# Expert slots of 512 and of 256 rows in a top-2 mixture-of-experts block

## The chip, the core and the metric

The kernel runs on one core of one Trainium2 chip. The metric is the time of one execution on the device, in microseconds (us). The core has five engines that run side by side and meet only at semaphores: TensorE (PE in the profile), VectorE (DVE), ScalarE (ACT), GpSimd (POOL) and SyncE (SP), and sixteen DMA engines that move data between DRAM and the on-chip memories.

## What is computed

The input x is 32 batches of 256 tokens with 128 features, 8192 tokens in all. First an attention layer with 16 heads is added to it. Then comes the part that the change is about: each token is sent to two of eight experts.

```python
logits = xn @ Wg + bg
vals, idx = jax.lax.top_k(logits, K)              # K = 2 of E = 8
topk_w = jax.nn.softmax(vals, axis=-1)
...
    a = xf @ W1a_e + b1a_e                        # 128 -> 512
    b = xf @ W1b_e + b1b_e                        # 128 -> 512
    y = jax.nn.silu(a) * b @ W2_e + b2_e          # 512 -> 128
    return (acc + w_e[:, None] * y, None)
```

Two experts per token make 16384 rows of work. Counting the top-2 choices of the reference over the drawn input gives, for experts 0 to 7: 2319, 2138, 2051, 1958, 1688, 2118, 2319 and 1793 rows.

## The kernel before

The first block of the program does the attention and the routing for all tokens. GpSimd scatters the rows (128 features, the number of the result row and the gate) with indirect DMAs (line 477) into a DRAM buffer `xs_dram`, in which every expert has a region of its own. At the end VectorE makes small tables from the row counts (lines 836 to 859), SyncE fills up the tail of each expert's region with empty rows (lines 441 to 445), and the block closes at a barrier of all engines.

The second block walks through 39 slots (`SLOT_TILES`) of 512 rows (`CHUNK`): 32 full chunks and seven for rounding up. All 39 are always worked through, whatever the counts. With the counts above 5, 5, 5, 4, 4, 5, 5 and 4 slots, 37 in all, hold rows, and the last two hold empty rows only. The table `slot_tile` says where in DRAM a slot's rows are, `expert` which weights it takes, and `must_land` how far the scatters of earlier slots must have landed before this slot's may start. In iteration j the engines do this, in this order:

- TensorE (lines 1300 to 1338): `hidden(0)` of slot j, the transposes of slot j+1's rows (line 1321), `hidden(1)`, the output matmuls of slot j-1 (line 1332), `hidden(2)`, `hidden(3)`. A `hidden(c)` is six matmuls (line 1311) of 512 columns, and waits until `h_ready` says that VectorE has finished hidden part c-2.
- ScalarE: silu (line 1230) of part 0, the copy of the next slot's transposed rows (1241), silu of part 1, the weights of the next slot (1220), silu of part 2, the four gate scalings of slot j-1 (1235), silu of part 3.
- VectorE: the product for part 0 (line 1260), a wait on `y_scattered` for the scatters of slot j-3 and then the move of result rows and gates (1269, 1270), the low part of the next slot's rows (1273), three small copies, the product for part 1, the low part of the weights (1285), the bias on slot j-1's output (1291), the products for parts 2 and 3.
- GpSimd (lines 1186 to 1206): for slot j-1 it waits for `y_weighted`, then for `y_scattered` as far as `must_land` says, and issues four indirect DMAs (line 1196), 128 rows each, which add into the output in DRAM. If slot j-1 has the expert of slot j-2, no token can be in both, and only slot j-3 must have landed. If the expert changes, slot j-2 must have landed.
- SyncE loads the rows of a slot (line 1158) into one of two buffers.

The slots 2 to 37 run in a hardware loop of two slots a turn (`Fori`), the others are written out. An engine reads the expert numbers of a turn from memory into registers first (line 1123).

Of the kernel before, what the change touches and what calls it, by code (L numbers as in the profile page):

```python
# [15 lines left out]
def build_program(nc, x_in, wq_in, wk_in, wv_in, wo_in, const_f32, const_bf16, const_dense, const_masked, ln_w_in, wg_in, bg_in, w1a_in, b1_in,  # L16
                  w1b_in, w2_in, b2_in, route_f32, route_bf16, empty_in, result_rows_in, out):
    fp32 = mybir.dt.float32
# [7 lines left out]
    P = 128  # L26
# [13 lines left out]
    SLOT_TILES = 2 * TILES * P // CHUNK + E - 1  # L40
# [9 lines left out]
    with ctx:  # L50
# [26 lines left out]
        rc = sb("rc", [P, 2 * E + 2 * (SLOT_TILES + 3)], fp32)  # L77
        preference, region_starts, slot_numbers = rc[:, 0:E], rc[:, E:2 * E], rc[0:1, 2 * E:2 * E + SLOT_TILES + 3]
        landed_rows = rc[0:1, 2 * E + SLOT_TILES + 3:]
# [20 lines left out]
        with ExitStack() as part_a:  # L100
# [34 lines left out]
            count = sba("count", [P, E], fp32)  # L135
            icount = sba("icount", [P, 2, E], i32)
            tiles = sba("tiles", [P, E], fp32)
            ends = sba("ends", [P, 4, E], fp32)
            skip = sba("skip", [P, E], fp32)
            past = sba("past", [1, SLOT_TILES + 3, E], fp32)  # L140
            skips = sba("skips", [1, SLOT_TILES + 3, E], fp32)
# [426 lines left out]
            def _(dve):  # L568
# [279 lines left out]
                numbers = slot_numbers.unsqueeze(2).to_broadcast([1, n_, E])  # L848
                link(tt(past[:, :, :], numbers, ends[0:1, 3, :].unsqueeze(1).to_broadcast([1, n_, E]), ALU.is_ge))
                link(nc.vector.tensor_reduce(expert_f[:, :], past[:, :, 0:E - 1], AX.X, ALU.add))  # L850
                link(nc.vector.tensor_copy(expert[:, :], expert_f[:, :]))
                link(tt(skips[:, :, :], past[:, :, :], skip[0:1, :].unsqueeze(1).to_broadcast([1, n_, E]), ALU.mult))
                link(nc.vector.tensor_reduce(tile_f[:, 0, :], skips[:, :, :], AX.X, ALU.add))
                link(tt(tile_f[:, 1, :], tile_f[:, 0, :], slot_numbers, ALU.add))
                link(nc.vector.tensor_copy(slot_tile[:, :], tile_f[:, 1, :]))
# [3 lines left out]
                stt(must_land[:, :], same_expert[:, :], -64.0, landed_rows, ALU.mult, ALU.add).then_inc(order_known, 1)  # L859
# [217 lines left out]
        with ExitStack() as part_b:  # L1077
# [47 lines left out]

            def slot_schedule(eng, iteration, load=True):

                def step(j):
                    e = experts(eng, max(j - 1, -1), 3) if load else None
                    if load and j < 0:  # L1130
                        e = (None,) + e
                    iteration(j // 2, j % 2, e, nxt=j + 1 < SLOT_TILES, mid=0 <= j < SLOT_TILES, last=j >= 1)
                for j in range(-1, 2):
                    step(j)
                with eng.Fori(1, SLOT_TILES // 2, 1) as k:
                    e = experts(eng, 2 * k - 1, 4) if load else (0,) * 4
                    for s in range(2):
                        iteration(k, s, e[s:s + 3], nxt=True, mid=True, last=True)
                for j in range(SLOT_TILES - 1, SLOT_TILES + 1):
                    step(j)  # L1140
# [4 lines left out]
            def _(sp):  # L1145
                def tiles_of(first_tile, n):

                    return nc.values_load_multi_w_load_instructions(slot_tile[0:1, bass.ds(first_tile + 1, n)], [sp.engine],  # L1148
                                                                    min_val=0, max_val=E * REGION + EMPTY_TILES - 1)[1]

                def load(k, s, tile=None):
# [5 lines left out]
                    rows = xs_dram[bass.ds(tile * CHUNK, CHUNK), :].rearrange("(t p) r -> p t r", p=P)  # L1157
                    sp.dma_start(xg[:, s, :, :], rows).then_inc(xg_loaded[s], 16)
# [5 lines left out]
                load(0, 0, first_tiles[0])  # L1164
                load(0, 1, first_tiles[1])
# [3 lines left out]
                with sp.Fori(1, SLOT_TILES // 2, 1) as k:  # L1169
                    load(k, 0)  # L1170
                    load(k, 1)
                load(SLOT_TILES // 2, 0)


                sp.wait_ge(y_scattered[0], 64 * ((SLOT_TILES + 1) // 2))
                sp.wait_ge(y_scattered[1], 64 * (SLOT_TILES // 2))
# [4 lines left out]
            def _(pool):  # L1181
# [4 lines left out]
                def iteration(k, s):  # L1186
# [8 lines left out]
                    for t in range(4):  # L1195
# [6 lines left out]
                for j in range(1, 4):  # L1202
# [210 lines left out]
```

## Time and profile before

| | |
|---|---|
| median of 3 runs | 1055.18 us (1053.76 to 1056.98) |
| the profiled execution's own time | 1053.42 us |
| its span, first to last instruction | 1051.6 us |
| mean granted clock of TensorE | 0.955 of full speed |
| busy: PE, DVE, ACT, POOL | 88%, 68%, 51%, 40% of the span |

The span falls into the attention and routing, up to about 632 us; the tables, the last scatters, the fills and the barrier, up to the first row load at 653 us; and the 39 slots with their scatters up to the end. Busy shares over the whole span mix these, so the stretches have to be read one by one. "Idle before" names what ended an engine's wait; it is inferred, and where two semaphores are waited for, only the later one counts.

### The profile page before, as it was taken

The numbers are of one execution on the slowest core, as the hardware profiler recorded it, in microseconds if no ns is written. First come the engines' busy times: TensorE is split into PE (matmuls) and PEld (weight loads), VectorE is DVE, ScalarE is ACT, GpSimd is POOL, SyncE is SP. The second block draws the span as 40 slices with busy tenths as digits, with TensorE's granted clock in tenths as the row PEclk, the third lists the DMA queues.
The fourth block names the chain that finished last, engine by engine and source line by source line (L and its number), as shares of the span: only waits on it lengthen the run. The fifth ranks groups of instructions, "written<-read, shape, count | busy, mean of one in ns | idle before, by whom it ended". The sixth has DMA issues, their size and how long they took to land. (4 is left out here: it accounts for less than half of the span.)

```text
span 1051.6 us, 25638 instructions
## 1 busy us (share of the span) xinstructions
PE 930.4 (88%) x7172; PEld 723.0 (69%) x7237; DVE 712.4 (68%) x2036; ACT 531.3 (51%) x1066; POOL 422.6 (40%) x372
## 2 busy tenths in 40 slices
PE   2689999999999999999799830899999999999994
PEld 1456666766666666666566620788888888888883
DVE  4656878888888888888587642566665665666651
ACT  2255555555555555555355500555565556555651
POOL 3000131243124322431232234166666666666666
PEclk9889999999999999999899955899999999999998
DMA  7757654555555555555655244343334343333330
GB/s 177 167 151 196 187 164 145 169 172 155 151 165 171 159 153 163 166 161 153 186 159 163 89 134 149 122 59 56 46 50 58 49 56 48 51 52 49 51 38 6
DMA packets 118995, 126.12 MB, mean 120 GB/s; under 512 B 18580, under 2 KB 89620, under 8 KB 118548
## 3 DMA queue, kind: packets, MB, share of 16 engines
q1 hardware_dynamic: 92392, 108.51, 36.5%
q0 software_dynamic: 26560, 17.09, 11.6%
q8 instruction: 21, 0.34, 0.1%
q14 instruction: 22, 0.18, 0.1%
HBM read 78.06 MB, written 52.72 MB: 124 GB/s over the span
## 5 line engine op out<-in xcount | busy, mean ns | idle before, releaser
L1196 POOL DMA_INDIRECT out_dram<-ys,result_now x156 | 247.9, 1589 | 154.1 <-DMA out_dram<-ys,result_now 60.8
L607 DVE TENSOR_REDUCE negmax<-sc 128x2 f32<-128x512 f32 (+1 forms) x384 | 245.9, 682 | 54.5 <-PE sc L908 50.9
L514 ACT ACTIVATE pk<-sc 128x512 f32<-128x512 f32 x384 | 209.0, 599 | 66.2 <-PE sc L908 61.0
L1311 PE MATMUL ab_ps<-xhl,w_now 128*128 128x512 f32 x936 | 237.6, 403 | 2.9 <-DVE w_now L1285 2.8
L1311 PEld LDWEIGHTS ab_ps<-xhl,w_now 128*128 128x128 f32 x936 | 171.9, 191 | 37.5 <-DVE w_now L1285 3.2
L1260 DVE SCALAR_TENSOR_TENSOR hT<-ab_ps,bias_now,sa 128x512 f32<-128x512 f32 x156 | 117.0, 750 | 107.7 <-ACT sa L1230 74.2
L1230 ACT ACTIVATE sa<-ab_ps,bias_now 128x512 f32<-128x512 f32 x156 | 106.7, 684 | 153.1 <-PE ab_ps L1311 149.8
L908 PE MATMUL sc<-km,dense 128*128 128x512 f32 x384 | 144.7, 458 | 26.1 <-DMA dense<-roles 26.1
L452 POOL TENSOR_SCALAR var_eps<-mean_var 128x2 f32<-128x2 f32 x32 | 6.1, 191 | 357.3 <-DVE mean_var L578 357.3
L1332 PEld LDWEIGHTS y_psb<-w,hT 128*128 128x128 f32 x1248 | 145.4, 192 | 4.9 <-issue 1.8
L1332 PE MATMUL y_psb<-w,hT 128*128 x1248 | 145.8, 275 | 1.3 <-DVE hT L1260 1.3
L908 PE MATMUL sc<-qm,dense 128*128 128x512 f32 x384 | 144.7, 458 | 0.0
L477 POOL DMA_INDIRECT expert_inputs<-xrows,slot_now x112 | 108.9, 972 | 56.7 <-issue 29.9
L520 ACT COPY oT<-x 128x512 f32<-128x512 f32 x64 | 37.5, 585 | 145.4 <-PE x L921 129.1
L877 PE MATMUL sc<-cb 128*128 128x256 bf16 x512 | 99.5, 275 | 0.8 <-DVE negmax L607 0.8
L908 PEld LDWEIGHTS sc<-km,dense 128*128 128x128 f32 x384 | 63.4, 194 | 38.9 <-issue 21.7
L918 PE MATMUL x<-pk,va 128*32 128x256 f32 x1024 | 82.0, 393 | 0.0
L874 PE MATMUL sc<-cb 128*128 128x512 bf16 x192 | 63.9, 387 | 10.2 <-issue 7.5
L908 PEld LDWEIGHTS sc<-qm,dense 128*128 128x128 f32 x384 | 63.9, 193 | 11.1 <-issue 0.6
L877 PEld LDWEIGHTS sc<-cb 128*128 128x128 bf16 x512 | 44.8, 98 | 21.1 <-issue 14.8
L1220 ACT ACTIVATE w_now<-w,ln_w 128x1024 fp32r x39 | 44.5, 1141 | 24.7 <-issue 24.7
L1285 DVE SCALAR_TENSOR_TENSOR w_now<-w,ln_w,w_now 128x1024 fp32r<-128x1024 f32 x39 | 50.7, 1300 | 5.8 <-ACT w_now L1220 5.8
(132 smaller groups left out, 1149.6 us busy)
## 6 DMA issues: line engine op xcount, KB each, us to landing
dense<-roles SPq DMA_DIRECT2D x256, 96.0 KB
roles<-hi SPq DMA_DIRECT2D x64, 256.0 KB
km<-roles SPq DMA_DIRECT2D x128, 96.0 KB
qm<-roles SPq DMA_DIRECT2D x128, 96.0 KB
xg<-expert_inputs SPq DMA_DIRECT2D x39, 264.0 KB, 3.0
roles<-lo SPq DMA_DIRECT2D x32, 256.0 KB
out_dram<-xs SPq DMA_DIRECT2D x32, 128.0 KB, 2.9
w<-in_dram SPq DMA_DIRECT2D x16, 256.0 KB, 3.6
```

The costliest lines, as they stand in the source:

```text
L477: nc.gpsimd.indirect_dma_start(xs_dram, bass.IndirectOffsetOnAxis(slots[:, choice, t:t + 1], 0), rows[:, t, choice, :], None).then_inc(sca ...
L514: nc.scalar.activation(out.rearrange("p g q -> p (g q)"), bank2(u, b), ACT.Exp).then_inc(exp_ready, 1)
L607: reduce(dst, src, AX.X, ALU.max, negate=True).then_inc(max_ready, 1)
L874: nc.tensor.matmul(bank, ident_bf, pattern, start=True, stop=False, skip_group_check=True)
L877: nc.tensor.matmul(diag, ident_bf, pattern[:, 0:2 * P], start=True, stop=False, skip_group_check=True)
L908: nc.tensor.matmul(bank_of(u, b), dense[:, par, p, w, b if u == 0 else u - 1, block], moving, start=False, stop=True, skip_group_check=Tru ...
L918: nc.tensor.matmul(X[1][32 * head:32 * head + 32, c * S:(c + 1) * S], va[:, par, 0, first_head + head, :], pk0[:, p, c, head, :], start=Tr ...
L1196: nc.gpsimd.indirect_dma_start(out_rows, bass.IndirectOffsetOnAxis(result_now[:, o, t:t + 1], 0), ys[:, o, t, :], None, bounds_check=TILES ...
L1230: nc.scalar.activation(sa[:, c % 2, :], ab_ps[c % 2][0][:, :], ACT.Silu, bias=bias_now[:, s, c:c + 1]).then_inc(silu_ready, 1)
L1260: stt(hT[:, s, c, :], ab_ps[c % 2][1][:, :], bias_now[:, s, FC + c:FC + c + 1], sa[:, c % 2, :], ALU.add, ALU.mult).then_inc(h_ready, 1)
L1311: last_i = nc.tensor.matmul(ab_ps[c % 2][ab][:, :], w1_now[:, s, wpart, ab, c * P:(c + 1) * P], xhl[:, s, xpart, :], start=m == 0, stop=m ...
L1332: last_i = nc.tensor.matmul(y_psb[o][:, t * D:(t + 1) * D], hT[:, o, c, t * P:(t + 1) * P], w2[:, bass.ds(e[0] * F + c * D, D)], start=c = ...
```

## The change

There are still 39 slots, but the last seven of them, numbers 32 to 38, hold 256 rows (`HALF_CHUNK`). An expert's rows are counted in units of 256; two units make a pair, and an odd one is left over. The tables now go over sixteen lists, eight of pairs and eight of odd units: first all pairs by expert, then all odd units by expert. If there are more than 32 pairs, those beyond take two small slots each (`second_halves` marks the second). With the counts above there are 70 units: 33 pairs (5, 4, 4, 4, 3, 4, 5, 4) and four odd units, of experts 1, 2, 5 and 6. So slots 0 to 31 hold the first 32 pairs, slots 32 and 33 the halves of expert 7's last pair, slots 34 to 37 the odd units, and slot 38 is empty. In a small slot each matmul of `hidden`, each silu, product and copy of rows has half the width, and there are half as many transposes, output matmuls, gate scalings and indirect DMAs. The weights of a slot are made as before. The hardware loop covers slots 2 to 29; slots 30 to 38 and the last iteration are written out. The semaphore counts for the landed scatters come from tables and helper functions that know which slots are small.

The core of the diff (left out: the widths written `n[..] * P`, of which one of each kind stands here, and declarations):

```diff
-    SLOT_TILES = 2 * TILES * P // CHUNK + E - 1
+    PAIRS = 2 * TILES * P // CHUNK
+    SINGLES = E - 1
+    SLOT_TILES = PAIRS + SINGLES
+    HALF_CHUNK = CHUNK // 2
+    FIRST_SINGLE = 32
...
-                link(tt(count[:, :], next_rows[:, :], region_starts, ALU.subtract))
-                link(ts_(count[:, :], count[:, :], float(CHUNK - 1), None, ALU.add))
-                link(nc.vector.tensor_copy(icount[:, 0, :], count[:, :]))
-                link(ts_(icount[:, 1, :], icount[:, 0, :], CHUNK.bit_length() - 1, None, ALU.logical_shift_right))
-                link(nc.vector.tensor_copy(tiles[:, :], icount[:, 1, :]))
-                link(ts_(skip[:, :], tiles[:, :], -1.0, float(REGION), ALU.mult, ALU.add))
-                link(nc.vector.tensor_copy(ends[:, 0, :], tiles[:, :]))
-                for m, step in enumerate((1, 2, 4)):
+                link(stt(icount[:, 0, :], next_rows[0:1, :], float(HALF_CHUNK - 1), region_starts[0:1, :], ALU.add, ALU.subtract))
+                nc.vector.tensor_copy(position[:, :], slot_positions)
+                nc.vector.memset(offsets[:, 0:1], 0.0)
+                ts_(icount[:, 1, :], icount[:, 0, :], CHUNK.bit_length() - 1, None, ALU.logical_shift_right)
+                link(ts_(icount[:, 2, :], icount[:, 0, :], CHUNK.bit_length() - 2, None, ALU.logical_shift_right))
+                link(nc.vector.tensor_copy(units[:, :, :], icount[:, 1:3, :]))
+                pairs = units[:, 0, :]
+                nc.vector.tensor_copy(ends[:, 0, 0:E], pairs)
+                link(stt(ends[:, 0, E:2 * E], pairs, -2.0, units[:, 1, :], ALU.mult, ALU.add))
+                for m, step in enumerate((1, 2, 4, 8)):
                     nc.vector.tensor_copy(ends[:, m + 1, 0:step], ends[:, m, 0:step])
-                    link(tt(ends[:, m + 1, step:E], ends[:, m, step:E], ends[:, m, 0:E - step], ALU.add))
+                    link(tt(ends[:, m + 1, step:2 * E], ends[:, m, step:2 * E], ends[:, m, 0:2 * E - step], ALU.add))
...
+                singles = position[:, FIRST_SINGLE + 1:FIRST_SINGLE + 1 + SINGLES]
+                all_ends = ends[:, 4, :]
+                stt(offsets[:, 1:2 * E + 1], all_ends, -2.0, list_starts[:, 1:2 * E + 1], ALU.mult, ALU.add)
+                link(stt(singles, split_places, all_ends[:, E - 1:E], pair_places, ALU.subtract, ALU.max))
+                stt(offsets[:, E:2 * E], pairs, 2.0, offsets[:, E:2 * E], ALU.mult, ALU.add)
+                link(tt(singles, singles, plain_places, ALU.min))
...
+                tt(skip[:, :], offsets[:, 1:2 * E + 1], offsets[:, 0:2 * E], ALU.subtract)
+                link(tt(past[:, :, :], position[:, :].unsqueeze(2).to_broadcast([1, n_, 2 * E]), by_list(all_ends), ALU.is_ge))
+                tt(skips[:, :, :], past[:, :, :], by_list(skip[:, :]), ALU.mult)
+                link(tt(steps[:, :, :], past[:, :, :], by_list(expert_steps), ALU.mult))
+                nc.vector.tensor_reduce(tile_f[:, 0, :], skips[:, :, :], AX.X, ALU.add)
+                stt(second[:, :], past[:, :, E - 1], 1.0, second_halves, ALU.is_lt, ALU.mult)
+                link(nc.vector.tensor_reduce(expert_f[:, :], steps[:, :, :], AX.X, ALU.add))
+                nc.vector.tensor_copy(expert[:, :], expert_f[:, :])
+                link(stt(tile_f[:, 1, :], position[:, :], 2.0, tile_f[:, 0, :], ALU.mult, ALU.add))
+                link(tt(slot_tile[:, :], tile_f[:, 1, :], second[:, :], ALU.add))
                 nc.vector.tensor_copy(tail_row[:, :], next_rows[0:1, :]).then_inc(routed, 1)
...
-                stt(must_land[:, :], same_expert[:, :], -64.0, landed_rows, ALU.mult, ALU.add).then_inc(order_known, 1)
+                link(tt(dropped[:, :], same_expert[:, :], last_rows_landed, ALU.mult))
+                tt(must_land[:, :], landed_rows, dropped[:, :], ALU.subtract).then_inc(order_known, 1)
...
+            loops = [(a, b) for a, b in ((1, FIRST_SINGLE // 2 - 1), ((FIRST_SINGLE + SINGLES + 2) // 2, SLOT_TILES // 2)) if b > a]
...
-                    for t in range(4):
+                    for t in range(n):
                         nc.gpsimd.indirect_dma_start(
...
-                            nc.scalar.activation(sa[:, c % 2, :], ab_ps[c % 2][0][:, :], ACT.Silu,
+                            nc.scalar.activation(sa[:, c % 2, 0:n[1] * P], ab_ps[c % 2][0][:, 0:n[1] * P], ACT.Silu,
...
-                        wait(dve, y_scattered[o], 64 * (k if s else k - 1))
+                        wait(dve, y_scattered[o], landed_through(k, s, 3, late))
...
-                                last_i = nc.tensor.matmul(ab_ps[c % 2][ab][:, :], w1_now[:, s, wpart, ab, c * P:(c + 1) * P],
-                                                          xhl[:, s, xpart, :], start=m == 0, stop=m == 2)
+                                last_i = nc.tensor.matmul(ab_ps[c % 2][ab][:, 0:n[1] * P], w1_now[:, s, wpart, ab, c * P:(c + 1) * P],
+                                                          xhl[:, s, xpart, 0:n[1] * P], start=m == 0, stop=m == 2)
```

## Rows read from the trace of the kernel before

**Rows 1.** The page's first line.
```profile
span 1051.6 us, 25638 instructions
```

**Rows 2.** Windows: length, busy us of PE, PEld, DVE, ACT, POOL; clock; DMA, GB/s.
```profile
510.00:515.00 5.00, 0.65 (x3) 0.68 (x4) 1.91 (x6) 0.00 (x0) 0.00 (x0) 0.80 0.74 201
515.00:520.00 5.00, 5.00 (x24) 4.35 (x22) 2.88 (x10) 1.97 (x4) 0.00 (x0) 0.50 0.18 47
520.00:525.00 5.00, 4.84 (x44) 2.80 (x44) 2.50 (x9) 1.02 (x2) 0.00 (x0) 0.68 0.41 117
664.00:1020.00 356.00, 355.94 (x2227) 315.81 (x2226) 221.47 (x450) 200.40 (x370) 227.86 (x144) 1.00 0.36 50
```

**Rows 3.** The chain of waits in order of time, one slot: start us, length us.
```profile
676.73 4.14 PE ab_ps L1311 x18
680.87 0.44 PE xt_ps L1321 x4
...
682.70 3.57 PE y_psb L1332 x32
686.27 4.14 PE ab_ps L1311 x18
```

**Rows 4.** Groups of instructions, 640 to 1052 us: count, busy us, mean ns, idle.
```profile
L1311 PE MATMUL ab_ps<-xhl,w_now 128*128 128x512 f32 x936 | 237.6, 403 | 2.9 <-DVE w_now L1285 2.8
...
L1260 DVE SCALAR_TENSOR_TENSOR hT<-ab_ps,bias_now,sa 128x512 f32<-128x512 f32 x156 | 117.0, 750 | 107.7 <-ACT sa L1230 74.2 <-PE ab_ps L1311 33.5
L1230 ACT ACTIVATE sa<-ab_ps,bias_now 128x512 f32<-128x512 f32 x156 | 106.7, 684 | 153.1 <-PE ab_ps L1311 149.8
L1285 DVE SCALAR_TENSOR_TENSOR w_now<-w,ln_w,w_now 128x1024 fp32r<-128x1024 f32 x39 | 50.7, 1300 | 5.8 <-ACT w_now L1220 5.8
```

**Rows 5.** Timeline of POOL, first DMA of slots 2, 3, 5 and 31: start, length.
```profile
700.52 1.55 POOL L1196 DMA_INDIRECT out_dram<-ys,result_now  x1 [2.50 <-DMA out_dram<-ys,result_now]
...
708.92 1.55 POOL L1196 DMA_INDIRECT out_dram<-ys,result_now  x1 [0.75 <-issue]
...
728.01 1.55 POOL L1196 DMA_INDIRECT out_dram<-ys,result_now  x1 [2.04 <-DMA out_dram<-ys,result_now]
...
976.14 1.55 POOL L1196 DMA_INDIRECT out_dram<-ys,result_now  x1 [2.44 <-DMA out_dram<-ys,result_now]
```

**Rows 6.** The instructions of line 1196, the scatters, its last line.
```profile
DMA to landing us min/median/max: 2.7/3.2/4.4
```

**Rows 7.** Timeline near the end: gate scalings of slot 35, its scatter, the last scatter.
```profile
1012.07 1.27 ACT L1235 ACTIVATE ys<-ys,gate_now 128x128 f32<-128x128 f32 x4
...
1014.31 1.55 POOL L1196 DMA_INDIRECT out_dram<-ys,result_now  x1 [2.44 <-DMA out_dram<-ys,result_now]
...
1046.19 1.55 POOL L1196 DMA_INDIRECT out_dram<-ys,result_now  x1 [0.31 <-issue]
```

**Rows 8.** Timeline, 612 to 639 us: half-width operations, and three of the tables.
```profile
612.93 0.37 ACT L537 COPY onT<-x 128x256 f32<-128x256 f32 x1 [4.28 <-PE x L1027]
...
614.62 0.42 DVE L634 TENSOR_TENSOR xs<-x,xs 128x256 f32<-128x256 f32 x1 [1.13 <-PE x L1034]
...
632.62 0.17 DVE L836 TENSOR_TENSOR count<-next_rows,rc 128x8 f32<-128x8 f32 x1
...
635.29 0.50 DVE L849 TENSOR_TENSOR past<-rc,ends 1x336 f32<-1x336 f32 x1
...
638.22 0.16 DVE L856 CAST tail_row<-next_rows 1x8 int32<-1x8 f32 x1
```

**Rows 9.** The instructions of line 444, the fills: ns min/median/max, first and last start.
```profile
L444 SPq DMA_DIRECT2D expert_inputs<-in_dram x8: 517/517/675, 641.6 to 646.7; - x8
...
DMA to landing us min/median/max: 3.2/4.9/5.1
```

**Rows 10.** The instructions of line 100, the barrier after the first block.
```profile
L100 POOLq DRAIN x1: 14642/14642/14642, 636.6 to 636.6; - x1
```

**Rows 11.** The chain of waits, 630 to 655 us, SyncE at the first row load.
```profile
652.58 0.06 SPq L1158
```

More of the change, by code:

```diff
@@ L847, in _ @@
                 n_ = SLOT_TILES + 3
[L848 to L852, printed above, removed]
@@ L1124, in experts, with tiles_in, increments, landed_through @@
                                                                 min_val=0, max_val=E - 1)[1]
+            def tiles_in(j):
+                return 2 if FIRST_SINGLE <= j < FIRST_SINGLE + SINGLES else 4
+            def increments(j):
+                return sum(16 * tiles_in(m) for m in range(j % 2, j + 1, 2))
+            def landed_through(k, s, back, late):
+                if isinstance(k, int):
+                    return increments(2 * k + s - back)
+                full = k + (s - back + 2 * SLOT_TILES) // 2 - SLOT_TILES + 1
+                return 64 * full - (32 * ((SINGLES + (FIRST_SINGLE + s - back + 1) % 2) // 2) if late else 0)
+            loops = [(a, b) for a, b in ((1, FIRST_SINGLE // 2 - 1), ((FIRST_SINGLE + SINGLES + 2) // 2, SLOT_TILES // 2)) if b > a]
+            def passes(eng, first, step, loop_step):
+                j = first
+                for m, (start, stop) in enumerate(loops):
+                    while j < 2 * start:
+                        step(j)
+                        j += 1
+                    with eng.Fori(start, stop, 1) as k:
+                        loop_step(k, m > 0)
+                    j = 2 * stop
+                while j < SLOT_TILES + 1:
+                    step(j)
+                    j += 1
             def slot_schedule(eng, iteration, load=True):
@@ L1168, in _, with step, loop_step @@
                              .to_broadcast([P, E * D])).then_inc(w2_loaded, 16)
[L1169 to L1176, printed above, removed]
+                def step(j):
+                    if j < SLOT_TILES:
+                        load(j // 2, j % 2, tiles_in(j))
+                def loop_step(k, late):
+                    load(k, 0, 4)
+                    load(k, 1, 4)
+                passes(sp, 2, step, loop_step)
+                for m in (SLOT_TILES - 2, SLOT_TILES - 1):
+                    sp.wait_ge(y_scattered[m % 2], increments(m))
                 sp.wait_ge(x1_stored, 16 * NB)
@@ L1201, in _, with loop_step @@
                 pool.wait_ge(order_known, 1)
-                for j in range(1, 4):
-                    iteration(j // 2, j % 2)
-                with pool.Fori(2, SLOT_TILES // 2, 1) as k:
+                def loop_step(k, late):
                     for s in range(2):
-                        iteration(k, s)
-                for j in range(SLOT_TILES - 1, SLOT_TILES + 1):
-                    iteration(j // 2, j % 2)
+                        iteration(k, s, 4)
+                for j in (1, 2, 3):
+                    iteration(j // 2, j % 2, 4)
+                with pool.Fori(2, loops[0][1], 1) as k:
+                    loop_step(k, False)
+                j = 2 * loops[0][1]
+                for start, stop in loops[1:]:
+                    while j < 2 * start:
+                        iteration(j // 2, j % 2, tiles_in(j - 1))
+                        j += 1
+                    with pool.Fori(start, stop, 1) as k:
+                        loop_step(k, True)
+                    j = 2 * stop
+                while j < SLOT_TILES + 1:
+                    iteration(j // 2, j % 2, tiles_in(j - 1))
+                    j += 1
             @block_b.scalar
@@ L1213, in _, with iteration @@
                 act.wait_ge(experts_loaded, 16 * (2 * E + 1))
-                def iteration(k, s, e, nxt, mid, last):
+                def iteration(k, s, e, nxt, mid, last, n, late):
                     j = 2 * k + s
@@ L1251, in _, with iteration @@
                 dve.wait_ge(experts_loaded, 16 * (2 * E + 1))
[L1253 removed]
+                def iteration(k, s, e, nxt, mid, last, n, late):
                     j, o = 2 * k + s, 1 - s
@@ L1301, in _, with iteration @@
                 pe.wait_ge(routed, 1)
-                def iteration(k, s, e, nxt, mid, last):
+                def iteration(k, s, e, nxt, mid, last, n, late):
                     j, o = 2 * k + s, 1 - s
@@ L1329, in iteration @@
                         wait(pe, y_ready, j - 2)
-                        for t in range(4):
+                        for t in range(n[0]):
                             for c in range(FC):
@@ L1338, in _, with slot_constants, tiles_in, landed @@
                 slot_schedule(pe, iteration)
+def slot_constants(E, TILES):
+    pairs, singles, first = TILES // 2, E - 1, 32
+    def tiles_in(j):
+        return 2 if first <= j < first + singles else 4
+    def landed(j):
+        return sum(16 * tiles_in(m) for m in range(j % 2, j + 1, 2))
+    slots = range(-1, pairs + singles + 2)
+    positions = [float(j if j < first else j - singles) for j in slots]
+    landing = [float(max(landed(j - 1), 64)) if j > 0 else 64.0 for j in slots]
+    last_landing = [16.0 * tiles_in(j - 1) for j in slots]
+    halves = [float(first <= j < first + singles and (j - first) % 2) for j in slots]
+    split = [i + 2.0 * pairs for i in range(singles)]
+    pair = [float(pairs + i // 2) for i in range(singles)]
+    plain = [float(pairs + i) for i in range(singles)]
+    steps = [1.0] * (E - 1) + [1.0 - E] + [1.0] * (E - 1) + [0.0]
+    starts = [2.0 * 17 * (m % E) for m in range(2 * E)] + [2.0 * 17 * E]
+    return positions + landing + last_landing + halves + split + pair + plain + steps + starts
 def layout_constants():
```

88 lines of the change are left out of this document (47 added, 41 removed).

## Prediction, made before the changed kernel ran

> **What bounds the kernel now.** I read the windows by stage first, because busy shares over the whole span [rows 1] mix stages. From 664 to 1020 us TensorE is busy in 355.94 of 356.00 us at the full granted clock, while POOL is busy in 227.86, DVE in 221.47 and ACT in 200.40 [rows 2]. So the slots are bound by TensorE. The chain of waits, read next in order of time, shows one slot repeating: 686.27 - 676.73 = 9.54 us, made of 24 matmuls of 512 columns in `hidden` (18 take 4.14 us, 0.230 each, so 5.52), four transposes (0.44) and 32 output instructions (3.57) [rows 3]. The group of line 1311 agrees: 936 = 39 x 24, and 2.9 us idle in all [rows 4]. Third I read POOL's timeline, since it is the next engine: a slot's four scatters take 4 x 1.55 with 0.30 between them, 7.10 us [rows 5], and then it waits. That wait costs nothing now, because 7.10 and a landing fit under 9.54.
>
> The end matters too: after the last scatter is issued (1046.19 + 1.55 = 1047.74) the span ends at 1051.6, so 3.9 us of drain and barrier follow whatever comes last [rows 1, 7].
>
> **The change, part by part.**
>
> *TensorE in a small slot.* 24 matmuls of 256 columns at half of 0.230, 2.76 us; 16 output instructions at 3.57/32 = 0.112, 1.79; two transposes, 0.22. Sum 4.77 us, exactly half. That a matmul with its weight load can go at this pace is what the output instructions show: one every 0.112 us, each with a load of 128x128 weights [rows 3]. If the 256-column ones took 0.130 instead, a slot would be 5.1 us, still not the longest below.
>
> *DVE and ACT in a small slot.* The nearest half-width rows are 0.42 us on DVE (128x256, PSUM and SBUF in) and 0.37 on ACT [rows 8]. A full product takes 0.75 and a full silu 0.68 [rows 4]; with the 0.27 and 0.22 that half the columns save between the full- and half-width forms I take 0.48 and 0.47. The weights stay at 1.30 on DVE [rows 4]; gate scalings are half of 1.27, 0.64 [rows 7]. The small copies cost about 0.4 together, an estimate. DVE: 4 x 0.48 + 2 x 0.42 + 1.30 + 0.4 = 4.5 us. But the two engines alternate, and the closed ring is longer: bias on the output 0.42, gate scalings on ACT 0.64, silu of part 3 on ACT 0.47, then on DVE product 3 and product 0 (0.96), copies and low part of rows (0.8), product 1 (0.48), low part of weights (1.30), back to the next bias. Sum 5.07, with handovers about 5.2 us. So the small slots are no longer TensorE's; they would run at 5.2 by this ring.
>
> *POOL in a small slot: the term that decides.* Two scatters take 1.55 + 0.30 + 1.55 = 3.40 us. Where the expert changes, the previous slot must have landed first. That wait is hidden in the kernel before and shows bare in one place: slot 2's first scatter started 2.50 us after slot 1's last issue, released by a landing, and 1.15 us off the beat of 9.54 that slots 3 and 5 are on (708.92, 728.01). It agrees with the parts: 3.2 from issue to landing [rows 6], plus 0.97 from a released wait to the next scatter (1014.31 against 1012.07 + 1.27) [rows 7], less the 1.55 of the issue itself, 2.6. A changed expert after slot 4 shows at most 2.04 [rows 5]; there the beat decided, so it is the lower bound. Without a change of expert the gap is 0.75. A small slot with a new expert therefore occupies POOL for 3.40 + 2.50 = 5.90 us, more than 5.2 and 4.77. With these counts, slots 34, 35, 36, 37 and 38 all change the expert; slots 32 and 33 don't.
>
> Beside that rule of landings stands one of the Trainium skill, "DMA: Bandwidth & Descriptors", section "Anatomy of one DMA — SWDGE (gpsimd) path": the fixed part of such a DMA, about 2.0 us, is mostly the receipt of the write and doesn't shrink with the bytes. The trace agrees in kind, with 2.7 us as the shortest landing [rows 6], and it speaks against this change: half slots don't get half landings. By the page's fit (2.0 plus 65536 bytes at 436 GB/s, 2.15 us, an estimate from that page) the gap would be 1.05 us shorter and five of them 5 us less; the sum below goes by the trace.
>
> *The end of the kernel, walked through.* Before, slot 31's first scatter is at 976.14 and POOL has been free since 976.14 - 2.44 = 973.70 [rows 5]. After, iterations 31 and 32 are shorter (0.22 of transposes, then 1.60 of hidden parts and transposes ahead of slot 31's output, and about half a microsecond of silu), so its data is ready at about 973.8, and POOL, which needs its 0.75, starts at 974.45. It ends at 981.55. Slot 32: 982.3 to 985.7. Slot 33 could follow at 986.5, but here the ring of buffers bites once: in iteration 34 DVE waits for slot 31 to land, whose last issue was at 980.0, so 983.2; then its copies, product 1, weights and bias (3.0 us), the gate scalings (0.64) and 0.97 put slot 33 at 987.8. Slots 34 to 38 follow at 5.90 each: 38 starts at 987.8 + 5 x 5.90 = 1017.3 and ends at 1020.7. With 3.9 of drain the span would end at 1024.6. DVE's later waits for landings pass at the same 5.90 and leave 0.7 to the ring of 5.2, so they don't add.
>
> *The tables.* The chain from line 836 to the end of line 856 takes 638.38 - 632.62 = 5.76 us [rows 8]. A linked small operation costs about 0.21 there (0.17 and the handover), an unlinked one about 0.07, and the 336-element ones 0.50. With 16 lists they have 672 elements: 0.17 + 2 x 0.33 = 0.83 each. Counting the new chain up to `routed`: 12 small linked 2.5, 13 small unlinked 0.9, three large linked 2.6, two large unlinked 1.4, the last one 0.16, together 7.6; the same counting gives 5.2 for the old one, which took 5.76. So `routed` comes 2 to 2.7 us later, say 2.2. Who waits for it is SP: its registers, eight fills, then the wait for `tails_filled` before the first row load. The last fill is issued at 646.7 and lands about 4.9 later, at 651.6 [rows 9]; SP reaches the load at 652.58 [rows 11], held until then by the barrier, which POOL's drain ended at 636.6 + 14.6 = 651.2 [rows 10]. So 1.0 us of the 2.2 is covered and 1.2 is paid. Bounds: 0, if the later fills let POOL's scatters land sooner or the fills land in their shortest 3.2, and 2.7, with no cover.
>
> *Everything else* is costed at nothing: the larger constants load, under attention; the written-out iterations, whose register reads lie under queued TensorE work as those of iterations 38 do now; row loads of half size, early by two slots; `must_land` one operation later, long before POOL's first scatter.
>
> **Sum.** 1024.6 + 1.2 = 1025.8 against 1051.6: 25.8 us less. The profiled execution of 1053.42 would become 1027.6; it lies 1.8 below the median of the runs, so from 1055.18 I forecast 1029.4 us. Seven half slots by TensorE alone would be 7 x 4.77 = 33.4 less; POOL's landings, with the drain unchanged, keep some of that.
>
> **The rivals.**
>
> *A, landings don't bind.* If landing and release fit in 0.75 us, DVE's ring of 5.2 bounds: iteration 33 starts at 972.1, iteration 39 at 972.1 + 31.2 = 1003.3, slot 38's scatters at about 1007.5 to 1010.9, span 1014.8 + 1.2 = 1016: 35.6 less, 1019.6 us. Against it stand the 2.50 gap and the 3.2 landing. A gap of 2.04 to 2.1 instead of 2.50 is the mild form, 2 us less than the forecast.
>
> *B, the clock falls.* TensorE has some 3 us of idle in iteration 34 (its parts 0 to 2 done at 981.5, product 1 not before 984.5) and about 1.1 us in each slot after. In the rows a stretch with PE busy 0.65 of 5 us had its clock go from full to half (mean 0.80), and it was still at 0.50 and 0.68 in the next two while busy throughout: (0.50 + 0.32) x 5 = 4.1 us lost [rows 2]. One such fall gives about 1033.5. If it stayed at the lower level (1.2 GHz) for five slots, each would take 9.54 instead of 5.90, 18 us more: 1047.6. The skill's page "TensorE: Matmul & The Clock Gate", section "HAM oscillation — how this bites in real kernels", describes just this, bursts that start cold after each wait. No gap of the slot stage now is long enough to show it there.
>
> *C, slower.* The program has eight more written-out slots on each engine, fetched once each instead of looped. If instruction fetch stalled each by a price p, beyond the 1.1 us of slack, the whole gain goes at 25.8 / 8 = 3.2, plus 1.1, so 4.3 us per slot; at 5 us it is 1061. Against it: the loop-free iterations 0, 1, 38 and 39 lie inside stretches where line 1311 idles 2.9 us in all [rows 4].
>
> *D, the change does less than it says.* More pairs than 32 are split, so nothing is skipped, and 39 slots always run. If the small matmuls were bound by weight loads at their full 0.230 us, a small slot would take 7.5 us: six of them make 10 us more than the forecast, 1039. The 0.112 of the output instructions speaks against it.
>
> **How the numbers follow.** Forecast 65%, A with its mild form 11%, B 13% (nearly all one fall), D 5%, C 2%, and 4% for a start that pays over 3 us. The range takes in the bounds of the gap (2.04 to 3.0, -2 to +3), of the start (-1.2 to +1.5) and of one fall: 1022 to 1039. A difference under 0.3%, about 3 us, can't be told from none with this kernel. Faster 0.97, same 0.01, slower 0.02.
>
> **What the profile after would show.** Two scatters a slot from slot 32 on, first ones 5.9 us apart from slot 34 to 38, idle before them 2.5 us, released by a landing. TensorE idle 1 us and more in each small slot; its 256-column matmuls 0.115 apart. The first row load at about 654.3, SP waiting for the fills. I am wrong if the scatters of slots 34 to 38 are spaced 5.2 or less, if the idle before them ends on ACT, or if the clock shows less than 1.00 after 975 us.

## Result, and the profile after

Four runs gave a median of 1024.51 us (1020.64 to 1026.56) against 1054.75 for the kernel before beside them; the ratio is 0.9706 (0.9673 to 0.9739), 30.2 us less. Measured twice more, beside its experiments, it gave 0.977 (0.9748 to 0.9792) and 0.9741 (0.9712 to 0.9771), medians 24.4 and 28.0 us less; the three gains average 27.6. The forecast was 25.8 us less, 1029.4 us in a range of 1022 to 1039, so the measured median lies 4.9 us below the forecast and near the lower end of the range. The profiled execution took 1023.83 us.

```profile
span 1021.7 us, 25287 instructions
```

The profiles differ also in the stage ahead of the tables, where the change does no more than load somewhat larger constants: the tables started at 632.62 and 634.39 us in two profiles of the kernel before, and at 630.19, 629.61 and 631.78 in three of the changed one. Five profiles don't show whether these 3 us are scatter or a side effect of the change; the changed kernel with only its register reads moved (below) had them start at 634.27. So the profiles are compared from the start of the tables on (differences of starts in the timelines, in us):

```
                           before   before(2)  after   after(2)  after(3)
tables' start to row load   20.50    21.16     21.72    21.77     21.82
row load to slot 0 scatter  27.21    27.08     26.70    26.57     26.80
slot 0 to slot 30 scatter  286.26   286.26    285.84   285.82    285.86
slot 30 scatter to the end  85.01    85.01     57.25    57.13     57.34
sum                        418.98   419.51    391.51   391.29    391.82
```

The means of the sums are 27.7 us apart. The last row alone is 27.8 less. The tables cost 0.9 (1.2 between the first two profiles), and the two rows between them give the same 0.9 back.

**The small slots.** POOL's timeline, the first scatters of slots 32 to 38 (answering to [rows 5]), and the second one of slot 38:

```profile
980.10 1.55 POOL L1256 DMA_INDIRECT out_dram<-ys,result_now  x1 [0.31 <-issue]
...
986.09 1.55 POOL L1256 DMA_INDIRECT out_dram<-ys,result_now  x1 [2.59 <-DMA out_dram<-ys,result_now]
...
992.57 1.55 POOL L1256 DMA_INDIRECT out_dram<-ys,result_now  x1 [3.08 <-ACT ys L1307]
...
998.54 1.55 POOL L1256 DMA_INDIRECT out_dram<-ys,result_now  x1 [2.57 <-ACT ys L1307]
...
1004.49 1.55 POOL L1256 DMA_INDIRECT out_dram<-ys,result_now  x1 [2.55 <-ACT ys L1307]
...
1010.15 1.55 POOL L1256 DMA_INDIRECT out_dram<-ys,result_now  x1 [2.26 <-DMA out_dram<-ys,result_now]
...
1015.54 1.55 POOL L1256 DMA_INDIRECT out_dram<-ys,result_now  x1 [1.99 <-DMA out_dram<-ys,result_now]
1017.39 1.55 POOL L1256 DMA_INDIRECT out_dram<-ys,result_now  x1 [0.30 <-issue]
```

From slot 33 to 38 they are 6.48, 5.97, 5.95, 5.66 and 5.39 us apart, where 5.90 each was forecast: 29.45 against 29.5 in sum. But in slots 34 to 36 the idle ends on ACT, which does the gate scalings (line 1307), and not on a landing. The prediction had named that as a sign of being wrong: the number was right and its reason was not. After the last issue (1018.94) only 2.8 us follow, not 3.9 as before the change.

Why is ACT late? DVE's timeline shows products 3 and 0 (line 1333; a product is VectorE's work on one hidden part), one slot's last and the next slot's first:

```profile
997.98 0.48 DVE L1333 SCALAR_TENSOR_TENSOR hT<-ab_ps,bias_now,sa 128x256 f32<-128x256 f32 x1 [0.73 <-ACT sa L1302]
999.72 0.48 DVE L1333 SCALAR_TENSOR_TENSOR hT<-ab_ps,bias_now,sa 128x256 f32<-128x256 f32 x1 [1.25 <-ACT sa L1302]
```

Between them DVE is idle for 1.25 us, and for 1.25 to 1.28 in the slots from 33 to 36. Silu 0, which it is said to wait for, was done at 998.85 (its row starts at 998.38 and is 0.47 long). What fills the gap stands among the instructions of line 1151, 960 to 1010 us (ns min/median/max), DVE's reads of the next three expert numbers:

```profile
L1151 DVEq FUSED_REGOPS  x22: 183/190/190, 964.9 to 1009.9; - x22
L1151 DVEq SEQ_ASSERT  x21: 23/23/23, 965.1 to 1005.5; - x21
...
L1151 DVEq TENSOR_LOAD <-expert x8: 742/757/786, 964.1 to 1009.1; - x8
```

0.76 + 3 x (0.19 + 0.02) = 1.4 us a slot. The Trainium skill, "DMA: Bandwidth & Descriptors", section "Latency and other measured facts", gives such a load a floor of about 0.6 us. The trace has shorter ones: in the small slots the shortest on DVE is 0.742 us, but over the whole kernel it is 0.347. The sum above uses the measured 0.76.

**The tables.** The chain of waits, 630 to 700 us:

```profile
637.85 0.17 DVE tail_row L883
638.04 0.76 SPq L455
...
646.20 5.15 DMA expert_inputs<-in_dram
...
651.91 3.04 DMA xg<-expert_inputs
```

and of SyncE's waits and the barrier's instructions:

```profile
SPq L1215 <- DMA expert_inputs<-in_dram: 2.9, 1, 2.9
```
```profile
L110 POOLq DRAIN  x1: 12052/12052/12052, 634.1 to 634.1; - x1
```

The tables took 7.82 us instead of 5.76. The whole path to the first load now goes through tables, fills and their landing (646.20 + 5.15 = 651.35). The barrier no longer holds anything: GpSimd's drain ended at 646.2, before the change at 651.2 [rows 10].

**The clock.** Windows around iteration 34 (columns as in [rows 2]):

```profile
982.00:986.00 4.00, 2.02 (x12) 1.85 (x12) 3.27 (x9) 1.26 (x5) 1.50 (x1) 0.90 0.52 69
986.00:990.00 4.00, 4.00 (x27) 4.00 (x26) 2.43 (x10) 2.30 (x4) 3.10 (x2) 0.68 0.02 0
990.00:994.00 4.00, 3.88 (x34) 3.71 (x33) 1.95 (x5) 2.66 (x8) 1.43 (x1) 1.00 0.17 38
```

TensorE was busy in 2.02 of 4 us, behind the wait for slot 31's landing, and then its granted clock went down: 0.50 of full speed, the lower level of 1.2 GHz, from 986 to 988 us, and 1.00 again from 990 on. Slot 34 came 6.48 us after slot 33, slots 35 and 36 at 5.97 and 5.95: rival B's one fall happened and cost 0.5 us here, not 4.1.

### The profile page after: what moved, and what is told of

Read it like the earlier page. It is cut to its first block, busy times and chain, and to the rows that moved or that the text cites. A ratio compares the mean times of both kernels' runs of the same rounds, so it can differ in the third digit from the quotient of the medians.

```text
span 1021.7 us, 25287 instructions
## 1 busy us (share of the span) xinstructions
PE 909.6 (89%) x7110; PEld 697.8 (68%) x7111; DVE 701.2 (69%) x2047; ACT 520.1 (51%) x1052; POOL 402.4 (39%) x358
## 4 chain that ended last, share of the span: by engine, by line
PE 71%; issue 7%; DMA 7%; DVE 7%; POOL 3%; SPq 2%; ACT 2%; DVEq 1%; POOLq 0%; ACTq 0%
PE ab_ps L1385 18%; PE sc L936 12%; PE y_psb L1406 11%; PE x L946 5%; PE sc L902 5%; PE sc L905 4%; POOL expert_inputs L491 3%; PE x L949 2%; DMA dense<-roles 2%; PE x L1100 2%; PE x L1062 2%; DMA out_dram<-ys,result_now 2%; PE xt_ps L1395 2%; DVE negmax L621 2%; PE x L966 1%
## 5 line engine op out<-in xcount | busy, mean ns | idle before, releaser
L1256 POOL DMA_INDIRECT out_dram<-ys,result_now x142 | 227.2, 1600 | 149.1 <-DMA out_dram<-ys,result_now 57.9
L1385 PE MATMUL ab_ps<-xhl,w_now 128*128 128x512 f32 (+1 forms) x936 | 221.1, 384 | 8.2 <-DVE hT L1333 5.2
L1385 PEld LDWEIGHTS ab_ps<-xhl,w_now 128*128 128x128 f32 x936 | 163.3, 192 | 38.9 <-DVE w_now L1359 7.6
L1333 DVE SCALAR_TENSOR_TENSOR hT<-ab_ps,bias_now,sa 128x512 f32<-128x512 f32 (+1 forms) x156 | 109.3, 701 | 103.8 <-ACT sa L1302 75.3
L1302 ACT ACTIVATE sa<-ab_ps,bias_now 128x512 f32<-128x512 f32 (+1 forms) x156 | 100.8, 646 | 138.8 <-PE ab_ps L1385 135.9
L1406 PEld LDWEIGHTS y_psb<-w,hT 128*128 128x128 f32 x1136 | 132.7, 192 | 3.9 <-issue 1.3
L1406 PE MATMUL y_psb<-w,hT 128*128 x1136 | 133.5, 275 | 1.1 <-DVE hT L1333 1.1
L902 PE MATMUL sc<-cb 128*128 128x512 bf16 x256 | 77.8, 386 | 0.0
```

Of the source, the lines that this page charges most:

```text
L902: nc.tensor.matmul(bank, ident_bf, pattern, start=True, stop=False, skip_group_check=True)
L1256: nc.gpsimd.indirect_dma_start(out_rows, bass.IndirectOffsetOnAxis(result_now[:, o, t:t + 1], 0), ys[:, o, t, :], None, bounds_check=TILES ...
L1302: nc.scalar.activation(sa[:, c % 2, 0:n[1] * P], ab_ps[c % 2][0][:, 0:n[1] * P], ACT.Silu, bias=bias_now[:, s, c:c + 1]).then_inc(silu_rea ...
L1333: stt(hT[:, s, c, 0:w], ab_ps[c % 2][1][:, 0:w], bias_now[:, s, FC + c:FC + c + 1], sa[:, c % 2, 0:w], ALU.add, ALU.mult).then_inc(h_ready, 1)
L1385: last_i = nc.tensor.matmul(ab_ps[c % 2][ab][:, 0:n[1] * P], w1_now[:, s, wpart, ab, c * P:(c + 1) * P], xhl[:, s, xpart, 0:n[1] * P], sta ...
L1406: last_i = nc.tensor.matmul(y_psb[o][:, t * D:(t + 1) * D], hT[:, o, c, t * P:(t + 1) * P], w2[:, bass.ds(e[0] * F + c * D, D)], start=c = ...
```

## Experiments

Two theories stand against each other. L, the prediction's: landings of the previous slot's scatters set the pace of the small slots. R: a ring of DVE, ACT and TensorE sets it, and the register reads that each written-out slot makes lie on that ring. "Tail" below is the time from slot 30's first scatter to the end, 57.2 us in the changed kernel.

**Landings taken away.** The table is made to say that every slot has the expert of the one before, so that none waits for the previous slot's scatters, and to keep that free of races odd slots add into a buffer of their own. The output therefore lacks the sums of the odd slots; this kernel is there for its trace, of one execution:

```diff
+        other_rows = nc.dram_tensor("other_rows", [TILES * P, D], fp32, kind="Internal").ap()
-                            out_rows, bass.IndirectOffsetOnAxis(result_now
+                            other_rows if o else out_rows, bass.IndirectOffsetOnAxis(result_now
-                link(tt(same_expert[:, 1:n_], expert_f[:, 1:n_], expert_f[:, 0:n_ - 1], ALU.is_equal))
+                link(tt(same_expert[:, 1:n_], expert_f[:, 1:n_], expert_f[:, 1:n_], ALU.is_equal))
```

> The changed kernel, but the scatters of odd slots go to a DRAM buffer of their own, so the output lacks half of its sums, and a slot waits only for the slot two before it to land, never for the previous one (the buffer is filled with x first, a 4 MB copy under attention). Theory L (landings set the pace of the small slots, as predicted): the first scatters of slots 34 to 38 come 5.2 us apart instead of 5.4 to 6.5. Theory R (the ring of DVE, ACT and TensorE sets it, lengthened by the register reads of each written-out slot): slots 34 to 36 stay 5.95 apart and only the last two, now 5.66 and 5.39, can come to the ring's own end. The end of the span, counted from slot 30's first scatter, was 57.25 us; L gives 54, R gives 56.5 to 57.3.

POOL's timeline, slots 33 to 38:

```profile
993.55 1.55 POOL L1258 DMA_INDIRECT other_rows<-ys,result_now  x1 [2.43 <-DMA out_dram<-ys,result_now]
999.53 1.55 POOL L1258 DMA_INDIRECT out_dram<-ys,result_now  x1 [2.58 <-ACT ys L1309]
1005.48 1.55 POOL L1258 DMA_INDIRECT other_rows<-ys,result_now  x1 [2.55 <-ACT ys L1309]
1011.44 1.55 POOL L1258 DMA_INDIRECT out_dram<-ys,result_now  x1 [2.56 <-ACT ys L1309]
1016.56 1.55 POOL L1258 DMA_INDIRECT other_rows<-ys,result_now  x1 [1.72 <-DMA out_dram<-ys,result_now]
1020.96 1.55 POOL L1258 DMA_INDIRECT out_dram<-ys,result_now  x1 [1.00 <-DMA other_rows<-ys,result_now]
```

5.98, 5.95, 5.96, then 5.12 and 4.40. Without any wait for the previous slot the beat of 5.95 stays: L falls. Only the last two slots come earlier, by 0.54 and 0.99. Landings of the previous slot are worth 1.5 us in this kernel. For slots 37 and 38 the view still names a DMA, but that is its inference: their gate scalings ended 0.94 and 0.95 us before, as they did 0.96 before slots 34 and 35 of the changed kernel, whose idle the view puts down to ACT. The tail was 55.0, between the 54 of L and the 56.5 of R. Of the 2.2 us that it is shorter, 1.5 are these two slots, 0.5 is slot 34, whose clock stayed at 1.00 here, and 0.2 slot 33.

**Reads moved, three ways.** All at once at slot 30; in the middle of each slot; and in three groups of four at slots 30 to 32:

```diff
 # all at slot 30
+                    if load and j == 2 * loops[0][1]:
+                        ahead.extend(experts(eng, j - 1, SLOT_TILES + 2 - j))
 # in the middle of slot j, for j + 1: ACT behind weights(), DVE behind the low part, PE behind the output matmuls
+                        read_next[0]()
 # in fours
+                    if load and first <= j < first + 3:
+                        ahead.extend(experts(eng, first - 1 + 4 * (j - first), 4))
```

> The changed kernel, but PE, ACT and DVE read the expert numbers of all written-out slots once, at slot 30, instead of three at every slot. Theory R: the idle of 1.25 us on DVE before product 0 of each small slot goes to about 0.5, the ring falls from 5.95 to about 5.2, and the landing wait then decides at 5.4 to 5.6; slot 30's first scatter to the end falls from 57.25 to about 55.5. Theory L: nothing changes beyond 0.3 us. The longer read at slot 30 (twelve values, about 3.3 us on DVE) may show as up to 1 us of idle there.

> The changed kernel, but in the written-out slots each of PE, ACT and DVE reads the next slot's three expert numbers in the middle of a slot, behind its long instruction (output matmuls, weights, low part of weights), not at the slot's start. Theory R (register reads lengthen the ring of DVE, ACT and TensorE): the idle on DVE before product 0 falls from 1.25 to about 0.2, and the first scatters of slots 34 to 36 come about 5.6 us apart (where the ring over the weights ended in the run with all reads ahead) instead of 5.95; slot 30's first scatter to the end about 55.2 instead of 57.3, with no idle of 2.7 at slot 30 to pay for. Theory L (landings): no change in the beat.

> The changed kernel, but the expert numbers of all written-out slots are read in three groups of four values, at slots 30, 31 and 32, and none after. Theory R: as with all reads ahead, the first scatters of slots 34 to 36 come 5.6 us apart and the last two 5.55 and 5.38 (landings), so slot 30's first scatter to the end takes 55.2 instead of 57.2; and since four values fit under a full slot, as they do in the hardware loop, slot 0 to slot 30 stays at 285.8 instead of 288.8. So 2 us less than the changed kernel beside it. If reads have no part in it: 57.2.

First scatters of slots 34 to 38 after the one before, and the stages:

```
                     34    35    36    37    38   slot 0 to 30   tail
changed kernel      6.48  5.97  5.95  5.66  5.39     285.84      57.25
all at slot 30      5.60  5.60  5.58  5.55  5.38     288.78      55.23
middle of the slot  6.70  6.16  6.17  5.57  5.38     285.82      57.86
in fours            5.58  5.59  5.60  5.56  5.39     285.85      55.58
```

With the reads gone from the slots the beat of slots 35 and 36 falls from 5.95 to 5.6, and to the same 5.6 by both ways. (The column of slot 34 isn't fit for this: the clock fell there in the first and third rows and stayed at 1.00 in the other two.) R had the direction right and the size wrong: it expected a ring of 5.2, with landings then deciding. The run with all reads at slot 30 shows what stopped it at 5.6:

```profile
1002.25 1.55 POOL L1263 DMA_INDIRECT out_dram<-ys,result_now  x1 [2.20 <-ACT ys L1314]
...
1002.36 0.48 DVE L1340 SCALAR_TENSOR_TENSOR hT<-ab_ps,bias_now,sa 128x256 f32<-128x256 f32 x1 [0.19 <-ACT sa L1309]
...
1004.53 1.28 DVE L1366 SCALAR_TENSOR_TENSOR w_now<-w,ln_w,w_now 128x1024 fp32r<-128x1024 f32 x1 [0.52 <-ACT w_now L1299]
```

Before product 0 DVE is now idle for 0.19 us instead of 1.25, but 0.52 us of new idle stand before the low part of the weights, where it waits for ACT's weights; the 0.73 before product 3 is the same in both. The idle of POOL still ends on ACT. Landings are close behind, though: slots 37 and 38, which they decide, keep their 5.55 and 5.38.

Reads in the middle of the slot were a miss: 5.6 had been expected, and the beat rose to 6.17. There DVE's reads stand between the low part of the weights and the bias, and that is a ring too, over ACT's weights; DVE's waits there, 976 to 1005 us, show both ends of it:

```profile
DVE ys L1376 <- issue: 1.7, 4, 0.5
DVE w_now L1368 <- ACT w_now L1299: 1.7, 4, 0.5
```

By its times that version was even 3.0 us below the changed kernel beside it, 1023.31 (1021.71 to 1025.40) against 1026.32 (1023.02 to 1027.08), though its stages are 0.6 us longer: medians of four runs don't settle differences of this size, and the comparisons of versions below rest on the stages.

So a read costs wherever no longer work covers it. Eleven at once aren't free in a full slot either; TensorE's timeline at slot 30, with nothing to do for 2.73 us:

```profile
949.81 1.62 PE L1392 MATMUL ab_ps<-xhl,w_now 128*128 128x512 f32 x6 [2.73 <-issue]
```

which is the 2.9 us more from slot 0 to 30, and eats the gain: 391.35 us from the tables' start to the end, as in the changed kernel (ratio to the kernel before 0.9792, 0.9775 to 0.9809). Four at a time cost nothing from slot 0 to 30, 285.85; slot 31 then came 8.40 after slot 30 instead of 8.11, which is 0.3 of the 0.4 that the tail is above the 55.2 expected. In time the version in fours can't be told from the changed kernel beside it: 1026.03 against 1024.47, ratios 0.9759 (0.9732 to 0.9786) and 0.9741 (0.9712 to 0.9771). Its profile has the tables starting at 634.27, 2.5 us later than the other's, which is more than the 1.8 that its tail is shorter.

**Bias before weights.**

```diff
+                    if small:
+                        biased()
                     if nxt:
                         dve.wait_ge(w_hi, j + 2)
```

> The changed kernel, but in the small slots DVE adds the output bias before it makes the low part of the weights, not after. Theory R: gate scalings and silu of part 3 on ACT then run beside the 1.28 us of weights, and the slot falls by the 1.0 us or so that they stand in the ring: beat to the landing's 5.4 to 5.6, span from slot 30's first scatter about 55.5. Theory L: the beat stays at 5.9.

In its one execution the beat stayed, 6.11, 5.97 and 5.94, where L had expected 5.9 and R 5.4 to 5.6. Since L has fallen by the run without landings, it is R that has to be mended. The tail was 55.5 all the same, since slot 33 came 4.66 after slot 32 instead of 5.96 to 5.99: there the order counts, because its output waits for the landing of slot 31. In the steady slots the bias now stood ahead of the weights and pushed them back instead: TensorE's first matmuls of a slot waited 3.7 us for DVE there in four waits, where they had waited 2.5. This doesn't fit R as it was worded, with one ring only; it fits a second ring of nearly the same length, output matmuls, bias, weights, product 2, next slot. The order alone doesn't shorten both.

**Row counts ahead of the tables.** `tail_row` is copied first and signals SyncE by a semaphore of its own; `routed` stays behind the tables:

```diff
+                nc.vector.tensor_copy(tail_row[:, :], next_rows[0:1, :]).then_inc(rows_known, 1)
                 link(stt(icount[:, 0, :], next_rows[0:1, :], ...
-                sp.wait_ge(routed, 1)
+                sp.wait_ge(rows_known, 1)
```

> The changed kernel, but the row counts are handed to SyncE before the tables are made, under a semaphore of their own, so that the fills start about 7.6 us earlier. The tables' price then leaves the path to the first row load. If the fills' landing is what the first load waits for (SyncE waited 2.9 us for it), the time from the start of the tables to the first row load falls from 21.7 to the barrier's own end, about 18.7 (3 us less). If the scatters of the rows get behind the earlier fills, as GpSimd's drain did before the change (5.5 us after its last issue, 3 us in the changed kernel), 1 to 2 us of that is given back.

From the tables' start (without the copy of `tail_row`, which now stands 0.1 us ahead of it) to the first load it took 17.8 us instead of 21.7, 3.9 less, where 3 had been expected. The load no longer waits for the fills. SyncE now stands 6.9 us at the barrier, and the last engine to arrive there is GpSimd:

```profile
L111 POOLq DRAIN  x1: 12058/12058/12058, 633.6 to 633.6; - x1
```

The drain ended at 645.7; those of the other engines had ended by 638.9 (the view of the waits names PE for the 6.9 us, whose drain had ended at 627.2). The last scatter started 13.0 us after the tables' start, within the 11.5 to 13.2 of the three profiles of the changed kernel, so the early fills didn't hold the scatters up. From the tables' start to the end it is 388.2 us against 391.5, 3.3 less. The ratio to the kernel before was 0.9733 (0.9717 to 0.9749), between the three of the changed kernel; it had no changed kernel beside it, so its time doesn't show the gain.

> Both edits: reads in the middle of the slot, and row counts handed to SyncE ahead of the tables. If the two places are apart, the gains add: 3.9 + 2.1 = 6.0 us under the changed kernel beside it.

This had the reads in the wrong place: 17.55 to the load, but a tail of 58.5. Instead of 6.0 us less it was 3.0 by the stages (388.3 against 391.3) and 2.7 by the medians, 1023.60 us against 1026.32 for the changed kernel beside it.

**Small slots in the middle.**

```diff
-    FIRST_SINGLE = 32
+    FIRST_SINGLE = 16
```

> The changed kernel with the seven small slots as numbers 16 to 22 instead of 32 to 38, so that the last slots are full. The small slots should keep their beat of 5.9 to 6.0, since the ring doesn't depend on where they are, but the clock may fall as at slot 34. The end gets longer: two more scatters after the last output (3.7 us) and full-width product, silu and gate scalings (about 1.5 us), while the backlog of GpSimd that the small slots meet after the full ones is worked off in the middle. Written-out slots then number more (15 to 24 and 37 to 39). I expect 3 to 5 us more than the changed kernel.

The beat in slots 18 to 20 was 6.46, 5.97, 5.95, the same as at the end, and after the first output scatter of slot 38 came 10.46 us instead of 6.16. From the tables' start to the end it is 395.0 against 391.3, 3.7 more, as expected. In time, 1027.71 (1025.28 to 1028.43) against 1026.32 (1023.02 to 1027.08), which the spread doesn't separate. So "the small ones last" is worth some 4 us by the stages, through the shorter end.

**Both together, and the two references.**

> The same reads, and the row counts handed to SyncE ahead of the tables. Start of the tables to the first row load 17.7 instead of 21.7, slot 0 to slot 30 at 286.4, from there to the end 55.2: together 5 us less than the changed kernel beside it.

> The changed kernel as reference for the two beside it: 21.7 us from the tables' start to the first row load, 285.8 from slot 0 to slot 30, 57.2 to the end. The attention stage ahead of the tables varies by 2 to 3 us from run to run.

> The kernel before, for a second profile: if the gain of 24.4 us on one chip and 30.2 on another differ by the stage ahead of the tables alone, the tables start within 3 us of 632.6 here (in either direction), while the stretches after it repeat: 20.5 us to the first row load, 27.2 to slot 0's scatter, 286.3 to slot 30's, 85.0 to the end.

> The changed kernel once more, as the reference for the three runs beside it. Same as before within the spread of the runs: 0.971 of the kernel before; 21.7 us from the start of the tables to the first row load, 57.3 us from slot 30's first scatter to the end.

Reads in fours with the row counts first: 17.98 + 26.62 + 286.25 + 56.71 = 387.6 us from the tables' start, 4.3 less than the changed kernel beside it (391.8), where 5 had been expected. The clock fell once more, and slot 34 came at 6.47 where 5.58 was the beat with the clock at 1.00: without the reads in the ring the fall cost 0.9 us here. Its median is 1021.48 (1018.23 to 1023.60) against 1024.47 (1020.98 to 1027.93), 3.0 us lower and the lowest of the four kernels of that job, with ratios of 0.9714 (0.9684 to 0.9744) and 0.9741 whose intervals overlap. It is the best version by its stages, 0.6 below the row counts alone; by its times that isn't settled. The references repeated the stages within 0.7 us, as the table at the top shows, with the tables' start 1.8 us away in the second profile of before.

## Why the prediction was right, and where it was not

- **TensorE bounds the full slots, half a slot is 4.77 us.** Right: six 256-column matmuls in 0.71 and sixteen output instructions in 1.78 in the chain of waits (0.118 and 0.111 each; 0.115 and 0.112 forecast).
- **Landings decide the small slots, 5.90 each.** This step failed. "Everything else is costed at nothing: ... the written-out iterations, whose register reads lie under queued TensorE work" left 1.25 us of idle a slot out of the ring, and the ring of 5.2 left out the way over ACT's weights. Its real length is 5.6 without reads and 5.95 with them. That 5.95 is so near 5.90 is luck, and by it the sum came out. With landings taken away the beat didn't move; their whole price was 1.5 us, in the last two slots, where the bare gap was 1.99 and 2.26 (2.15 and 1.99 with the reads ahead), and not the 2.50 that was taken. The 2.04 of slot 5 had been read as a lower bound of it; but where the beat decides, the landing has come in time, so such a gap bounds the landing's price from above. Of the three signs of being wrong that the prediction named, two came: idle that ends on ACT, and a clock below 1.00. The third, a spacing of 5.2 or less, did not.
- **Slot 31's landing bites in iteration 34.** Right: DVE waited 1.44 us there for it, and slot 33 came 21.64 us after slot 30's scatter, where 987.8 - 966.59 = 21.2 had been worked out.
- **The drain, 3.9 us.** Off by 1.1: 2.8 after the last issue. Why it is shorter was not tried.
- **The tables, 2.2 later and 1.2 paid.** 2.06 and 1.22 in the first two profiles, 0.9 by the means. The path was right as well: SyncE waits for the fills.
- **Sum.** From the tables on, 27.7 measured and 25.8 forecast. The 1.9 between them are the drain (1.1), the rows from the load to slot 30 (0.9), and small differences that cancel. The time of the first job gained 30.2, 2.5 more than these stages; the other two jobs gained 24.4 and 28.0, so that is scatter as far as is known.
- **Rivals.** A was wrong as a mechanism for the same reason as the forecast: the ring was not at 5.2. B happened once, at an eighth of its price; why so little is only argued: DVE's idle left slack on TensorE, and with the reads gone the price was nearly double. C: in slots 35 and 36 all of DVE's idle has a cause other than instruction fetch, 1.25 us of reads and 0.73 of silu; what the written-out slots do cost is the reads. D did not occur.

## What to carry to other kernels

When slots get shorter, what was hidden under the longest engine doesn't shrink with them: list the fixed costs of each engine's sequencer, register reads included, and close every ring between engines, before taking the one wait that can be seen as the bound. A number that agrees is no proof of its reason; look at what ends the idle time, and take the suspected wait away. A step that only needs the first value of a chain (here the row counts) is worth signalling before the rest of it: for one semaphore the first load came 3.9 us earlier and the end, by the stages, 3.3.

## What was unexpected of the hardware

A read of three values into registers held DVE for 1.25 us between two operations, and eleven at once held TensorE for 2.73, while four at a time under a full slot cost nothing from slot 0 to 30. GpSimd's drain, counted from the end of the last scatter's issue, took 5.5 and 5.6 us before the change, where the fills started 3.2 and 4.1 us ahead of that scatter; 3.5, 5.0 and 5.2 in the changed kernel, where they started 0.6, 1.9 and 1.9 ahead; and 2.0 with the row counts first, where they started 9.8 ahead and were all issued before it. So the drain seems to wait longer while fills are under way, which no run tested by itself. And TensorE's clock went down in slot 34 of all three profiles of the changed kernel after 2.02 to 2.04 busy us of 4, though it cost only half a microsecond; with all reads at slot 30 it stayed at 1.00 after 2.07 of 4 (987 to 991 us), and with reads in fours and row counts first it fell after 2.55 of 4. The busy share of that stretch alone doesn't tell the two cases apart.
